# A two-layer normalised convolution: split chains, doubled parameters, one split ring, and 32 steps of the middle tensor on chip

**Trace summary.** How to read it: one execution, slowest core, us unless ns; L and a number is a source line. 1 busy time by engine, 2 the same in 40 slices (tenths; PEclk the granted TensorE clock), 3 DMA queues, 4 the chain that set the end, 5 groups by cost and what they waited for, 6 DMA issues and landing times.

```text
span 3267.5 us, 111815 instructions
## 1 busy us (share of the span) xinstructions
PE 2837.0 (87%) x50080; PEld 1575.7 (48%) x50080; DVE 2701.7 (83%) x3789; ACT 2305.5 (71%) x2097; POOL 823.1 (25%) x1893
## 2 busy tenths in 40 slices
PE   0577799988999899997999979998899989999798
PEld 0233455445544455444544545444454445556466
DVE  8899898888979889787987979888798887777544
ACT  0356487776877678775777757777577766888687
POOL 0111123222322233222232222322233213232222
PEclk9999899999999999999999989999899999999899
DMA  9899499997999889997999979999799997898578
GB/s 395 306 417 353 165 408 396 401 358 278 416 401 400 312 325 416 389 391 279 357 408 393 393 252 390 398 402 367 248 413 397 397 351 256 304 362 306 203 278 344
DMA packets 315218, 1145.68 MB, mean 351 GB/s; under 512 B 35696, under 2 KB 35952, under 8 KB 314736
## 3 DMA queue, kind: packets, MB, share of 16 engines
q1 hardware_dynamic: 194816, 705.26, 58.4%
q0 software_dynamic: 118912, 432.59, 32.7%
q10 hardware_dynamic: 1008, 0.68, 0.1%
HBM read 705.85 MB, written 432.54 MB: 348 GB/s over the span
## 4 chain that ended last, share of the span: by engine, by line
DMA 42%; DVE 24%; PE 21%; ACT 6%; issue 2%; POOL 2%; SPq 0%; ACTq 0%; DVEq 0%
DMA ins<-x 39%; PE conv L494 21%; DVE split L702 11%; ACT split L394 5%; DVE x_moments L563 4%; DVE y_moments L714 4%; POOL ins L755 2%; DMA y<-outs 1%; DVE mv_x L579 1%; ACT outs L427 1%; DVE mv_y L583 1%; DMA out<-outs 1%; DMA ins<-y 0%; PE stat L468 0%; DVE full L677 0%
## 5 line engine op out<-in xcount | busy, mean ns | idle before, releaser
L494 PE MATMUL conv<-split,w_high 64*64 64x512 f16 x32768 | 2262.0, 385 | 217.7 <-ACT outs L427 120.6
L494 PEld LDWEIGHTS conv<-split,w_high 64*64 64x64 f16 x32768 | 1025.4, 108 | 1057.9 <-ACT outs L427 183.6
L702 DVE SCALAR_TENSOR_TENSOR split<-ins,factor,split 128x1026 f16<-128x1026 f32 (+1 forms) x832 | 1063.5, 1279 | 426.6 <-ACT split L394 413.1
L394 ACT ACTIVATE split<-ins,factor 128x1026 f16<-128x1026 f32 (+1 forms) x832 | 951.2, 1144 | 490.9 <-POOL ins L755 403.5
L494 PE MATMUL conv<-split,w_low 64*64 64x512 f16 x16384 | 1297.5, 384 | 0.0
L427 ACT ACTIVATE outs<-conv,shift,undo 128x1024 f32<-128x1024 f32 x808 | 967.1, 1197 | 286.3 <-PE conv L494 257.7
L494 PEld LDWEIGHTS conv<-split,w_low 64*64 64x64 f16 x16384 | 530.3, 108 | 395.3 <-issue 23.2
L563 DVE BATCH_NORM_STATS2 x_moments<-y_cache 128x6 f32<-128x512 f32 x916 | 582.1, 680 | 9.8 <-DMA y_cache<-x_rows 9.0
L755 POOL TENSOR_TENSOR ins<-ins,pads 128x4 f32<-128x4 f32 x520 | 212.8, 409 | 1301.9 <-DMA ins<-x 1232.4
L714 DVE BATCH_NORM_STATS2 y_moments<-outs 128x6 f32<-128x512 f32 x608 | 389.5, 682 | 40.5 <-ACT outs L427 39.6
L780 POOL DMA_DIRECT2D out<-outs x512 | 290.4, 567 | 493.9 <-ACT outs L427 470.7
(11 more groups left out here) (65 smaller groups left out, 334.5 us busy)
## 6 DMA issues: line engine op xcount, KB each, us to landing
ins<-x SPq DMA_DIRECT2D x520, 513.0 KB, 8.3
out<-outs POOLq DMA_DIRECT2D x512, 512.0 KB, 7.5
y_cache<-x_rows SPq DMA_DIRECT2D x458, 512.0 KB, 10.2
y<-outs POOLq DMA_DIRECT2D x304, 512.0 KB, 7.9
ins<-y SPq DMA_DIRECT2D x304, 512.0 KB, 7.0
ins<-x_rows SPq DMA_DIRECT2D x54, 512.0 KB, 5.1
y_end<-y_cache POOLq DMA_DIRECT2D x8, 512.0 KB, 7.2
ins<-y_end SPq DMA_DIRECT2D x8, 256.0 KB, 5.6
```

Of the source, the lines that this page charges most:

```text
L394: nc.scalar.activation(half_of(l, b, g, 0), source(l, b, g), ACT.Identity, scale=factor[l][:, of:of + 1]).then_inc(high_done[l], 1)
L494: last = pe.matmul(conv[lane * HALF:(lane + 1) * HALF, n % 2, h, :], weights[l][ks, of, dg, dn, :], split[l][ks, slot, half, lane, dn:dn + ...
L702: nc.vector.scalar_tensor_tensor(half_of(l, b, g, 1), source(l, b, g), factor[l][:, of:of + 1], half_of(l, b, g, 0), ALU.mult, ALU.subtrac ...
```

**Starting point.**

| what | us |
|---|---|
| median of 3 runs (lowest to highest) | 3258.43 (3247.4 to 3262.64) |
| the profiled execution | 3269.32, span 3267.5 |
| TensorE matmuls busy | 2837.0 (87%) |
| VectorE busy | 2701.7 (83%) |
| ScalarE busy | 2305.5 (71%) |
| GpSimd busy | 823.1 (25%) |
| DMA | 1145.68 MB, mean 351 GB/s |

**Reference program.**

```python
def _gn(v, G=4, eps=1e-5):
    B_, C_, H_, W_ = v.shape
    g = v.reshape(B_, G, C_ // G, H_, W_)
    m = jnp.mean(g, axis=(2, 3, 4), keepdims=True)
    s = jnp.var(g, axis=(2, 3, 4), keepdims=True)
    return ((g - m) / jnp.sqrt(s + eps)).reshape(v.shape)
...
    x = x + _L0_conv_ref(_gn(x), L0_conv_weight, L0_conv_bias)
    x = x + _L1_conv_ref(_gn(x), L1_conv_weight, L1_conv_bias)
    return x
```

**Change tried.** The chain is cut into more pieces (aggregation of x in two halves, the finish in two parts F 0 and F 1, the padding of the rim as R), and the finish of layer 0 of image b+1 and layer 1 of image b is one ladder over both. The factors, shifts and weights of layer 1 are held twice, by the parity of the image, as those of layer 0 were. Both layers share one ring of six split slots in place of a ring of four each; the padding column of a layer-1 slot is written by GpSimd for every group, and TensorE waits for it. CACHED goes from 26 to 32, with the slots of odd images in reverse order, HEAD from 6 to 10, and the chunks of x are spread over the first 50 of 54 pairs of tasks, most into slots of y_cache that are free at that time.

```diff
-HEAD = 6
+HEAD = 10
 LOOK = 3
 RING = 4
+SPLITS = 6
 INS = 4
 OUTS = 4
 FIRST_RING = 8
 CHUNKS = 64
-CACHED = 26
+CACHED = 32
...
-    tasks, splits, chunks = [], {}, {}
-    early, late, on_pe = {}, {}, {}
+    tasks, splits, chunks, chain, on_pe = [], {}, {}, {}, {}
 
     def put(table, n, *items):
         table.setdefault(n, []).extend(items)
+
+    def moments_of_x(n, image):
+        put(chain, n - 4, ("A", 0, image, 0))
+        put(chain, n - 3, ("A", 0, image, 1))
+        put(on_pe, n, ("mean", 0, image))
+        put(chain, n, ("D", 0, image))
+        put(on_pe, n + 2, ("var", 0, image))
+
+    def moments_of_y(n, image):
+        put(chain, n - 3, ("A", 1, image))
+        put(on_pe, n, ("mean", 1, image))
+        put(chain, n, ("D", 1, image))
+        put(on_pe, n + 2, ("var", 1, image))
+
+    def finish(n, *pairs):
+        put(chain, n, ("F", 0, pairs))
+        put(chain, n + 1, ("F", 1, pairs))
+        for i, (l, image) in enumerate(pairs):
+            put(chain, n + 2 + i, ("P", l, image))
+            put(on_pe, n + 3 + i, ("bias", l, image))
+            put(chain, n + 4 + i, ("B", l, image))
+            if l:
+                put(chain, n + 7, ("R", l, image))
 
     for t in range(T):
         tasks.append(Task(0, 0, t))
     index = 0
-    for t in range(T - 8):
-        for _ in range(2 if t < 8 else 1):
+    for t in range(T - 14):
+        for _ in range(2 if t < CHUNKS - T + 14 else 1):
             put(chunks, t, (1, index))
             index += 1
     assert index == CHUNKS
-    put(late, T - 8, ("A", 0, 1))
-    put(on_pe, T - 7, ("mean", 0, 1))
-    put(late, T - 7, ("D", 0, 1))
-    put(on_pe, T - 6, ("var", 0, 1))
-    put(late, T - 6, ("F", 0, 1), ("P", 0, 1))
-    put(on_pe, T - 4, ("bias", 0, 1))
-    put(late, T - 4, ("B", 0, 1))
-    put(late, T - 1, ("A", 1, 0))
-    put(on_pe, T, ("mean", 1, 0))
-    put(late, T, ("D", 1, 0))
-    put(on_pe, T + 1, ("var", 1, 0))
-    put(late, T + 1, ("F", 1, 0), ("P", 1, 0))
-    put(on_pe, T + 3, ("bias", 1, 0))
-    put(late, T + 3, ("B", 1, 0))
+    moments_of_x(T - 10, 1)
+    finish(T - 8, (0, 1))
+    moments_of_y(T + 2, 0)
+    finish(T + 4, (1, 0))
     for t in range(HEAD):
         tasks.append(Task(0, 1, t))
 
     for b in range(1, B):
-        base = len(tasks)
+        base, end = len(tasks), len(tasks) + 2 * (T - HEAD)
+        for p in range(T - HEAD):
+            tasks.append(Task(1, b - 1, T - 1 - p))
+            tasks.append(Task(0, b, p + HEAD))
+        for t in range(HEAD - 1, -1, -1):
+            tasks.append(Task(1, b - 1, t))
+        moments_of_y(end + 2, b)
+        if b == B - 1:
+            finish(end + 4, (1, b))
+            break
+
         index = 0
-
-        room = [0.2 if T - 1 - p <= seam and p + HEAD < seam else 1.2 for p in range(T - HEAD)]
-        for p in range(T - HEAD):
-            while b < B - 1 and index < round(CHUNKS * sum(room[:p + 1]) / sum(room)):
+        room = [0.2 if T - 1 - p <= seam and p + HEAD < seam else 1.2 for p in range(T - HEAD - 4)]
+        for p in range(len(room)):
+            while index < round(CHUNKS * sum(room[:p + 1]) / sum(room)):
                 second = base + 2 * p in chunks
                 put(chunks, base + 2 * p + second, (b + 1, index))
                 index += 1
-            tasks.append(Task(1, b - 1, T - 1 - p))
-            tasks.append(Task(0, b, p + HEAD))
-        end = len(tasks)
-        for t in range(HEAD - 1, -1, -1):
-            tasks.append(Task(1, b - 1, t))
-        if b < B - 1:
-            assert index == CHUNKS
-            put(late, end - 2, ("A", 0, b + 1))
-            put(on_pe, end - 1, ("mean", 0, b + 1))
-            put(late, end - 1, ("D", 0, b + 1))
-            put(on_pe, end, ("var", 0, b + 1))
-            put(late, end, ("F", 0, b + 1), ("P", 0, b + 1))
-            put(on_pe, end + 2, ("bias", 0, b + 1))
-            put(late, end + 2, ("B", 0, b + 1))
-            put(late, end + 1, ("A", 1, b))
-            put(on_pe, end + 3, ("mean", 1, b))
-            put(late, end + 3, ("D", 1, b))
-            put(on_pe, end + 4, ("var", 1, b))
-            put(late, end + 4, ("F", 1, b))
-            put(on_pe, end + 6, ("bias", 1, b))
-            put(late, end + 7, ("P", 1, b), ("B", 1, b))
-            for t in range(HEAD):
-                tasks.append(Task(0, b + 1, t))
-        else:
-            put(late, end, ("A", 1, b))
-            put(on_pe, end + 1, ("mean", 1, b))
-            put(late, end + 1, ("D", 1, b))
-            put(on_pe, end + 2, ("var", 1, b))
-            put(late, end + 2, ("F", 1, b))
-            put(on_pe, end + 3, ("bias", 1, b))
-            put(early, end + 5, ("P", 1, b), ("B", 1, b))
-            held = end + HEAD
+        assert index == CHUNKS
+        moments_of_x(end - 3, b + 1)
+        finish(end + 4, (0, b + 1), (1, b))
+        for t in range(HEAD):
+            tasks.append(Task(0, b + 1, t))
     for t in range(T - 1, -1, -1):
         tasks.append(Task(1, B - 1, t))
 
     for n in range(len(tasks)):
-        at = n - LOOK
-        if held <= n < held + LOOK:
-            at = held - 1
-        put(splits, at, n)
-    return tasks, splits, chunks, early, late, on_pe
+        put(splits, n - LOOK, n)
+    return tasks, splits, chunks, chain, on_pe
...
-    def in_cache(image, index):
-
-
-        if image < 2:
-            return True
-        n = chunk_task[image, index] - number[Task(1, image - 2, T - 1)]
-        return 6 <= n < 2 * (T - HEAD - RING)
-
-    chunk_task = {c: n for n in chunks_at for c in chunks_at[n]}
-    cache_chunks = [c for n in sorted(chunks_at) for c in chunks_at[n] if in_cache(*c)]
+
+
+
+    def cache_slot(image, i):
+        return CACHED - 1 - i if image % 2 else i
+
+
+
+    def chunk_places(image, n):
+        if image == 1:
+            return CACHED - RING
+        pair = (n - number[Task(1, image - 2, T - 1)]) // 2
+        for first, end, i in ((5, 18, 0), (18, 33, 12), (33, 49, CACHED - RING)):
+
+            assert i + RING + 1 <= first and end <= SEAM + i - HEAD
+            if first <= pair < end:
+                return i
+        return None
+
+    chunk_spot = {}
+    for n in sorted(chunks_at):
+        for c in chunks_at[n]:
+            i = chunk_places(c[0], n)
+            if i is not None:
+                chunk_spot[c] = (len(chunk_spot), i + len(chunk_spot) % RING)
+    cache_chunks = list(chunk_spot)
...
+    halves = [(tasks[m].layer, tasks[m].image, g) for n in range(-LOOK, len(tasks))
+              for m in splits.get(n, ()) for g in new_groups(tasks[m])]
+    half_at = {k: i for i, k in enumerate(halves)}
...
-        split = [sb(f"split{l}", [P, RING, 2, LANES, PAIRS + 1], F16) for l in range(2)]
+        split = sb("split", [P, SPLITS, 2, LANES, PAIRS + 1], F16)
...
-        w_high = [sb(f"w_high{l}", [P, 2, 2, 2, HALF], F16) for l in range(2)]
-        w_low = [sb(f"w_low{l}", [P, 2, 2, 2, HALF], F16) for l in range(2)]
+        w_high = [sb(f"w_high{l}", [P, 2, 1 + l, 2, 2, HALF], F16) for l in range(2)]
+        w_low = [sb(f"w_low{l}", [P, 2, 1 + l, 2, 2, HALF], F16) for l in range(2)]
...
+            if (image, index) in chunk_spot:
+                n, i = chunk_spot[image, index]
+                return y_cache[:, cache_slot(image - 1, i), :, :], chunk_loaded[n % RING], 16 * (n // RING + 1)
...
-                    n = cache_chunks.index((image, index))
-                    before = cache_chunks[n - RING] if n >= RING else None
-                    if before and before[0] == image:
-                        sp.wait_ge(chunk_done, CHUNKS * image + before[1] + 1)
-                    elif before:
-
-                        step = T - RING + n % RING
-                        sp.wait_ge(low_done[1], place(1, image - 2, step + 1) + 1)
-                        if step == T - 1:
+                    n, i = chunk_spot[image, index]
+                    if n >= RING:
+                        before = cache_chunks[n - RING]
+                        sp.wait_ge(chunk_done, CHUNKS * before[0] + before[1] + 1)
+                    if image >= 2:
+
+                        sp.wait_ge(low_done[1], place(1, image - 2, T - i) + 1)
+                        if i == 0:
                             sp.wait_ge(y_end_stored, 16 * (image - 1))
...
-                    if at >= RING:
-                        act.wait_ge(conv_done, done_with(l, at - RING) + 1)
-                        if l == 1:
-                            act.wait_ge(rim_taken, at - RING + 1)
-                    of = 0 if l else b % 2
+                    i = half_at[l, b, g]
+                    if i >= SPLITS:
+                        before = halves[i - SPLITS]
+                        act.wait_ge(conv_done, done_with(before[0], place(*before)) + 1)
+                        if before[0] == 1:
+                            act.wait_ge(rim_taken, place(*before) + 1)
...
-                    to = y_cache[:, t - SEAM, :, :]
+                    i = t - SEAM
```

(194 more changed lines are left out.)

142 lines of the change are left out of this document (53 added, 89 removed).

**Effect.** Faster: a run takes 6.4% less time than it did.

The changed kernel takes 3051.52 us (3050.32 to 3052.46) against 3255.14 us of the kernel before: ratio 0.936, interval 0.9339 to 0.938. The profiled execution has a span of 3049.8 us and a granted TensorE clock of 0.99 over the run, where 0.967 stood before. VectorE's busy time fell only from 2701.7 to 2670.5 us, and the traffic from 1145.68 to 1095.43 MB.

The account below looks back on a forecast made before the run. The prediction took TensorE, VectorE and DMA as nearly tied, with the loss at seams between images. Seams (70 to 105 us) and on-chip steps (20 to 35) summed to about 128 us less: 3130 us, range 3060 to 3215.

Parts of the forecast that it names:

- The forecast's step on the seams: At the seam between images, the recut chain and single ladder give back 10 to 15 of 20 us, seven times: 70 to 105 us.
- The tasks free of moments of x: At the seam, the chain gets 20 instead of 12 tasks without moments of x; counted within the 70 to 105 us.
- The forecast's 375 lost matmuls: From 1100 to 1175 us, at a seam, TensorE falls some 375 matmuls short of 3 x 436, over 20 us.
- The step on the transfers and VectorE's limit: Within images, six more on-chip steps save 15 us of DMA; VectorE's 283 us per 100 tasks leaves 3 to 5 per image.
- The way to the other side: TensorE waits for GpSimd's copy per group of y and VectorE's denser stretch starves it: 3300 us; chance of slower 0.08.
- The forecast's two terms: Seams between images, 70 to 105 us less, and six more steps on chip, 20 to 35 us less in all.

Follow-up runs that it names:

- old placement: The changed kernel with the chains of six seams placed as in the kernel before, 32 steps and ten head tasks kept: 3157.2 us, ratio 0.9668.

**Why the prediction was right in direction and too small.**

**The main cause: TensorE no longer stands, in its own program order, behind the chain's work on VectorE.** The change puts the sum of the means three or four tasks behind the aggregations that feed it, where it stood one (x) or two (y) behind, and the sum of the variances two tasks behind the sum of the means instead of one. With only the aggregations put back to one task ahead of their sums at six seams, and the variances to one task behind, the kernel took 3148.08 us: 94 us of the 204 came back, 16 us per seam. TensorE's waits over the whole run (us in total, times, longest; the longest for mv_x is the start of the program), for the aggregations of x and y and for the bias product's factors, in the kernel before, in the changed one, and with the aggregations put near:

```profile
PE stat L455 <- DVE mv_x L579: 134.4, 8, 93.5
PE stat L468 <- DVE own L636: 45.1, 15, 5.8
PE stat L455 <- DVE means L584: 21.0, 8, 6.2
```

```profile
PE stat L484 <- DVE mv_x L614: 95.2, 2, 94.0
...
PE stat L497 <- DVE own L685: 27.4, 10, 5.2
...
PE stat L484 <- DVE means L621: 1.6, 2, 0.9
```

```profile
PE stat L484 <- DVE mv_x L614: 133.4, 8, 93.6
...
PE stat L484 <- DVE means L621: 31.6, 7, 4.9
```

So some 68 of the 94 us are the two waits for the aggregations themselves. The same three waits, less the one at the start, go with the losses of the other runs too (us, one trace each):

| run | loss, us | waits for mv_x, means | wait of the bias product |
|---|---|---|---|
| the kernel before | 204 | 40.9, 21.0 | 45.1 |
| the change | 0 | 1.2, 1.6 | 27.4 |
| aggregations near | 94 | 39.8, 31.6 | 28.6 |
| the whole old placement, at six seams | 101 | 32.8, 13.8 | 51.3 |
| two ladders instead of the merged one | 19 | 1.2, 0.9 | 44.2 |
| finish and publishing in one piece | 10 | 1.2, 0.9 | 36.9 |

The losses do not add, since the runs undo overlapping things, and how the 101 us of the old placement (3157.2 us) divide between the sums and the bias product was not tried. The waits say that the sums are the larger part: 44 us more for them and 24 us more for the bias product. Whether the aggregation of x in one piece has a share in the 94 us was not tried either; that of y is in one piece in the changed kernel as well, and its sum waits 1.6 us in all.

At one seam of the run with the aggregations near, the sum of x waited 6.4 us, in front of convolutions that were ready: 183 matmuls followed it without another wait. Not all of the 6.4 us is the aggregation (3.58 us): in VectorE's program order it stood behind a low split that had waited 2.9 us for the high split of its group.

**The forecast's step on the seams.** It counted the empty place rightly at over 20 us a seam, and then took back only 10 to 15 of it, 70 to 105 us at seven seams; it gives no working for that share, so the rest was kept as a cost without a reason. The trace after shows the place filled: 1312 matmuls in the 75 us around a seam, 928 before, which is 22 us; the old placement at six seams cost 101 us, 17 each. The aggregations run as long as they did (3.8 and 3.6 us). So the chain's time on VectorE need not be paid for by TensorE: it was paid where TensorE waited for it in order, and with three tasks between producer and consumer the convolutions of those tasks hide it. The forecast had the wait in its rows, 6.2 us in one piece, and named beside it the chains in front of the split-lows; but the convolutions' waits for low splits are 13.2 us over the whole run before and 11.3 after, and the wait at the sums is what went. The tasks free of moments of x, 20 in the forecast, are 28 by the diff (four pairs, ten tasks and ten head tasks), but with this room and the old placement the seam is as empty as before: 514 matmuls in the emptiest 50 us, where the kernel before has 500.

**The clock was read and not priced.** The granted clock over 75 us of the seam was 0.86 before and 0.98 after. In the run with the aggregations near, TensorE stood for 4.9 us, and then 40 matmuls took 4.36 us (109 ns each) and the next 48 took 2.75 us (57 ns each): the lower and the upper of its two levels, 1.2 and 2.4 GHz. The windows of the two stretches (columns: busy us and instruction counts of TensorE's matmuls, its weight loads, VectorE, ScalarE and GpSimd, then the granted clock, the DMA share and GB/s):

```profile
1095.00:1099.70 4.70, 4.68 (x51) 2.09 (x51) 1.67 (x4) 0.00 (x0) 0.00 (x0) 0.64 0.60 217
1099.70:1103.00 3.30, 3.30 (x62) 1.96 (x62) 0.90 (x1) 2.38 (x3) 0.86 (x3) 1.00 0.23 90
```

The Trainium skill (TensorE: Matmul & The Clock Gate, What's actually happening) says that the default state is throttled and activity releases it. The trace agrees: after the wait the clock was 0.64 on average over 4.7 us, and 1.00 once those matmuls had run. A wait of TensorE so costs its own length and some slow matmuls behind it: here 40 x 52 ns, 2.1 us, and at two waits in each of six seams some 25 us, an estimate from these lines that fits what the 68 us of waits leave of the 94. The forecast's 375 lost matmuls held this loss already, but it was not told apart from the chain's time, and so not seen to go with the wait.

**The step on the transfers and VectorE's limit.** Six more steps on chip were put at 15 us per image less traffic, of which 20 to 35 us in all would count, because VectorE, with the moments of x pressed into fewer pairs, would need 283 us for 100 tasks. With 26 steps on chip and all else changed the kernel took 3113.89 us: the steps are worth 56 us, some 10 us per image where 3 to 5 had been counted. The term was mis-sized on VectorE's side, for 283 us is no floor: in the changed kernel 4841 matmuls, 100.9 tasks, took 275 us, with VectorE busy for 260.54 us of them. The 283 us multiplied mean durations, 1.28 us for a low split and 0.68 for a moment pass. In the chain of the kernel before, back to back, they stand closer (start us, us to the next piece, what):

```profile
1113.73 1.29 DVE split L702
1115.02 1.20 DVE y_moments L714 x2
1116.22 1.18 DVE split L702
1117.40 1.20 DVE x_moments L563 x2
1118.60 1.18 DVE split L702
```

A split takes 1.18 us of the chain and two moment passes 1.20 us: the listed durations of successive instructions overlap by some 0.1 us for each split and 0.16 us for two moments. The sum for 100 tasks is then 100 x 1.18 + (50 + 64) x 1.20 = 255 us, an estimate from these lines, and TensorE needs about 256 us at 468 matmuls per 25 us. So the two engines are nearly tied, well under 283 us. The trace of the change agrees: VectorE is 24.52 and 25.00 us busy of 25 in two windows with 464 and 468 matmuls (columns as above).

```profile
875.00:900.00 25.00, 24.92 (x464) 13.20 (x456) 24.52 (x31) 21.48 (x20) 6.76 (x20) 1.00 1.03 414
900.00:925.00 25.00, 25.00 (x468) 13.74 (x464) 25.00 (x33) 21.98 (x21) 5.98 (x21) 1.00 0.99 367
```

**The way to the other side** was that TensorE would starve behind GpSimd's copy of the padding column. The wait exists, 77 times at about 1 us each (us in total, times, longest):

```profile
PE conv L525 <- POOL split L820: 79.6, 77, 2.5
```

What it costs net was not tried; the kernel with it is 204 us faster all the same.

**The sum.** The forecast's two terms add up to 90 to 140 us less; it gives no reason for taking 128 of these. Measured, the old placement of six seams is 101 us and the six steps on chip 56 us; undone together they cost 161 us (3218.97 us). The other 48 us had no term in the forecast, except that it counted a seventh seam. By the traces of that run and of the kernel before they lie in four places: some 7 us up to the first image's rim, 17 us over the next five images, 17 us in the last image (358 to 340 us between evictions of the rim, with the last seam, which these runs did not undo) and 7 us in the final 64 tasks (176 to 169 us). What causes them was not tried: ten head tasks, the doubled parameters, the shared ring, the moments of x away from the chain and the first and last seam are left for it.

**What to carry to other kernels.**

A tiny instruction that depends on a slow producer on another engine can hold up everything behind it in its own engine's program: here a sum that waited for an aggregation of 3.6 us kept TensorE idle for 6.4 us, in front of convolutions that then ran without a wait. So put it as many tasks behind the producer as the schedule allows, and look for it in the list of waits by its small tile. A producer that is long but off the path does not have to be made faster. To find whether an engine is a limit, take the distance from one instruction to the next in a dense stretch, not mean durations times counts.

**What the runs showed that was not expected.**

- Two aggregations per seam two or three tasks further ahead of their sums, and two sums of variances one task further back, are worth 94 us over six seams, nearly three fifths of what the old placement and the 26 steps cost together (161 us). The sums are small: two matmuls in 0.4 to 0.6 us.
- Listed durations on VectorE overlap: 1.28 us for a split, 1.18 us from one instruction to the next. The Trainium skill (VectorE: DVE Perf Modes, The DRAIN you can't avoid) says that the next operation does not start until the pipeline is empty, and that one that is not held starts earlier. Here splits and moment passes start about 0.1 us before the listed end of the one before, which agrees with the second of these.
- The fullest mid-image windows moved 414 to 416 GB/s with a share of 1.03, before and after. At 416 GB/s the 50.25 MB saved are 121 us, and with 26 steps 56 us came back: not quite half. In the last image, which loads no x a second time, the six steps are worth nothing: 340.3 us with 26 steps on chip (2592.9 to 2933.2 us, between evictions of the rim) and 340.7 with 32 (2530.9 to 2871.6), at shares of 0.92 and 0.88.
